# A rotary step from one projection, with its halves exchanged by a transfer

### What does this kernel compute?

```python
def _rotate_half(x):
    d = x.shape[-1] // 2
    return jnp.concatenate([-x[..., d:], x[..., :d]], axis=-1)
...
q = q * cos + _rotate_half(q) * sin
k = k * cos + _rotate_half(k) * sin
scores = jnp.einsum('bhsd,bhtd->bhst', q, k) / jnp.sqrt(jnp.float32(D))
causal = jnp.triu(jnp.full((S, S), -jnp.inf, dtype=jnp.float32), k=1)
probs = jax.nn.softmax((scores + causal[None, None]).astype(jnp.float32), axis=-1)
out = jnp.einsum('bhst,bhtd->bhsd', probs, v)
```

### What was edited?

For pairs 1 to 7 the rotary step projects once. The rows of weights and of the tables are ordered so that the two halves of a rotary pair lie on neighbouring partitions. In its slot VectorE multiplies the projection by sine into an SBUF tile (RA); SyncE exchanges neighbouring partitions of it by two transfers (RSW); one slot later VectorE multiplies the projection in PSUM by cosine, and three slots after the first it subtracts RSW. The steps stand in other slots. The projections have PSUM bank 0 for themselves; the other works share a ring of three banks. The stacks of the first half of the tokens wait for fewer scores, and transfers are issued in order of slots. ScalarE, not VectorE, copies the rows of maxima, between the two exponentials of a slot. Pair 0, ahead of the loop, keeps both projections.

```diff
-WORK_BANKS, FIRST_WORK_BANKS = 4, 3
-HIGH_LAG = 2
-WB = P + HD
-WCOLS = PAIRS * WB
+WORK_BANKS, RING_BANKS = 4, 3
+SWAP_LAG = 3
+HIGH_LAG = SWAP_LAG + 1
+FIRST_COLS = 2 * P
+WCOLS = (PAIRS + 1) * P
...
-ROPE_SLOTS = (0, 3, 9, 13, 15, 19, 21, 23)
+FIRST_ROPE_SLOTS = (0, 4, 8, 12, 15, 18, 21, 24)
+ROPE_SLOTS = (-6, -1, 4, 8, 12, 16, 20, 24)
...
+STACK_SLOTS = (17, 29, 34, 38)
+HALF_THROUGH = max(u for u, (c, k) in enumerate(UNIT) if k < S // P // 2) + 1
...
-    for swapped in range(2):
-        if rope_of_slot(w, swapped):
-            k, pair = rope_of_slot(w, swapped)
-            second.append(("rope", 2 * k + swapped, 2 * pair))
+    if rope_of_slot(w, 0):
+        k, pair = rope_of_slot(w, 0)
+        second.append(("rope", k, 2 * pair))
...
+BANKS, _ring = [], 0
+for _kind, _a, _e, _ in ALL_WORKS:
+    if _kind == "rope" and _e:
+        BANKS.append(0)
+    else:
+        BANKS.append(1 + _ring % RING_BANKS)
+        _ring += 1
...
-                    sp.wait_ge(scores_ready, 2 * ((pair_ - 1) * SLOTS + (slot + 1) * UNITS))
+                    sp.wait_ge(scores_ready, 2 * ((pair_ - 1) * SLOTS + slot * UNITS + (UNITS if half else HALF_THROUGH)))
...
+            def exchange(k, pair_):
+
+                m = (pair_ - 1) * ROPES + k
+                sp.wait_ge(rope_halves, m + 1)
+                for row in range(2):
+                    sp.dma_start(RSW[row:P:2, :], RA[1 - row:P:2, :]).then_inc(halves_exchanged, 16)
+
+            def slot(w):
+
+                first, second = WORKS[w]
+                for kind, a, e, _ in second:
+                    if kind == "mrow":
+                        mrow(e, a)
+                    elif kind == "rope":
+                        exchange(a, e // 2)
+                pair_, at = divmod(w, SLOTS)
+                if pair_ + 1 < PAIRS and at in STACK_SLOTS:
+                    stack(pair_ + 1, *divmod(STACK_SLOTS.index(at), 2))
...
+            def rotate(k, pair_, bank):
+
+                c, m = ROPE_PARTS[k][1], (pair_ - 1) * ROPES + k
+                v.wait_ge(rope_ready, 2 * ROPES + m + 1)
+                v.tensor_tensor(RA[:, :], WK[:, bank, :], SIN[:, c * CH:(c + 1) * CH], ALU.mult).then_inc(rope_halves, 1)
+
+            def times_cosine(k, pair_, bank):
+
+                c, m = ROPE_PARTS[k][1], (pair_ - 1) * ROPES + k
+                v.wait_ge(rope_halves, m + 1)
+                v.tensor_tensor(WK[:, bank, :], WK[:, bank, :], COS[:, c * CH:(c + 1) * CH], ALU.mult)\
+                    .then_inc(rope_scaled, 1)
+
+            def add_halves(k, pair_, bank):
+
+                m = (pair_ - 1) * ROPES + k
+                rb = RB0 if pair_ == 1 else RB
+                v.wait_ge(rope_scaled, m + 1)
+                v.wait_ge(low_ready, m + ROPES - (RB_BUFS - 1))
+                v.wait_ge(halves_exchanged, 32 * (m + 1))
+                v.tensor_tensor(rb[:, k % RB_BUFS, :], WK[:, bank, :], RSW[:, :], ALU.subtract).then_inc(rope_summed, 1)
...
                 first, second = WORKS[w]
                 works(first)
+                if rope_of_slot(w, 1):
+                    times_cosine(*rope_of_slot(w, 1), 0)
+                if rope_of_slot(w, SWAP_LAG):
+                    add_halves(*rope_of_slot(w, SWAP_LAG), 0)
                 works(second)
...
+            def mrow_copy(c, n, e):
+
+                act.wait_ge(mrow_ready, chunk(e, c) + 1)
+                act.wait_ge(mrow_stacked[c % 2], 32 * e + 16 * (c // 2))
+                act.activation(MT[:, c % 2, :], WK[0:4, bank_of(n), 0:P], ACT.Copy, scale=-1.0 / MSHIFT)\
+                    .then_inc(mt_copied, 1)
...
-                    probs(w + LAG)
+                    probs(w + LAG, (0,))
+                for kind, a, e, n in WORKS[w][1]:
+                    if kind == "mrow":
+                        mrow_copy(a, n, e)
+                if w + LAG < TOTAL:
+                    probs(w + LAG, (1,))
```

More of the change, by code:

```diff
@@ L66 @@
 FIRST_TRANSPOSES = TOTAL - 1 + TURN_LAG
-ROPE_SLOTS = (0, 3, 9, 13, 15, 19, 21, 23)
+FIRST_ROPE_SLOTS = (0, 4, 8, 12, 15, 18, 21, 24)
+ROPE_SLOTS = (-6, -1, 4, 8, 12, 16, 20, 24)
+ROPE_AT = {pair * SLOTS + at: (k, pair + 1) for pair in range(PAIRS - 1)
+           for k, at in enumerate(ROPE_SLOTS if pair else FIRST_ROPE_SLOTS)}
+STACK_SLOTS = (17, 29, 34, 38)
+HALF_THROUGH = max(u for u, (c, k) in enumerate(UNIT) if k < S // P // 2) + 1
 ROPE_PARTS = ((0, 0), (0, 1), (1, 0), (1, 1), (0, 2), (0, 3), (1, 2), (1, 3))
@@ L86, in rope_of_slot @@
 def rope_of_slot(w, lag):
[L88 to L91, removed]
+    return ROPE_AT.get(w - lag)
 def pieces_of_slot(w):
@@ L134 @@
 ALL_WORKS += [use for places in WORKS for place in places for use in place]
-RING = [0] + [1 + (len(PROLOGUE) + j) % FIRST_WORK_BANKS for j in range(FIRST_WORK_BANKS)]
 FFN_ADDED, _seen = {}, 0
@@ L141 @@
         _seen += _kind == "ffn"
-BANKS = [1 + n % FIRST_WORK_BANKS if n < len(PROLOGUE) else RING[(n - len(PROLOGUE)) % WORK_BANKS]
-         for *_, n in ALL_WORKS]
+BANKS, _ring = [], 0
[5 more added lines that the diff above has]
+        _ring += 1
 SCORES_AFTER = (12, 16, 20)
@@ L177, in build @@
         WQ = sb("WQ", [P, WCOLS])
[L178 to L181, removed]
+        RA = sb("RA", [P, CH])
+        RSW = sb("RSW", [P, CH])
+        WQH = sb("WQH", [P, WCOLS], F16)
+        WQL = sb("WQL", [P, WCOLS], F16)
+        WKH = sb("WKH", [P, WCOLS], F16)
+        WKL = sb("WKL", [P, WCOLS], F16)
         GGH = sb("GGH", [P, PAIRS * D], F16)
@@ L252, in build @@
         G32 = XN[:, 0:PAIRS, :].rearrange("p t d -> p (t d)")
-        LAST_BANKS = [WK[:, bank, :] for bank in BANKS[-4:]]
+        LAST_BANKS = [WK[:, bank, :] for bank in [0] + BANKS[-3:]]
         E4 = (ST[:, 0, :], ST[:, 1, :], LAST_BANKS[0], LAST_BANKS[2])
@@ L291, in build @@
         rope_product, rope_swapped = sem("rope_product"), sem("rope_swapped")
+        rope_halves, rope_scaled, rope_summed = sem("rope_halves"), sem("rope_scaled"), sem("rope_summed")
+        halves_exchanged = sem("halves_exchanged")
         high_ready, low_ready = sem("high_ready"), sem("low_ready")
@@ L318, in build, with other_blocks @@
         block = ctx.enter_context(nc.Block())
[L320 to L327, removed]
         def first_block(w):
-            return w[:, 0:WB]
+            return w[:, 0:FIRST_COLS]
+        def other_blocks(w):
+            return w[:, FIRST_COLS:]
         def bank_of(n):
@@ L355, in bank_read @@
             if kind == "rope":
-                return rope_product, e // 2 * (2 * ROPES) + a + 1
+                return (rope_summed, (e // 2 - 1) * ROPES + a + 1) if e else (rope_product, a + 1)
             if kind == "max":
@@ L384, in _ @@
                 sp.dma_start(SIN[:, cs], sinT[:, cs]).then_inc(t_in[half], 16)
-            sp.dma_start(WQ[:, WB:], wqT[:, WB:]).then_inc(w_in[1], 16)
+            sp.dma_start(other_blocks(WQ), other_blocks(wqT)).then_inc(w_in[1], 16)
             for half in range(2):
-                sp.dma_start(WKU[half * L:half * L + L, WB:], wkT[:, WB:]).then_inc(w_in[2], 16)
+                sp.dma_start(other_blocks(WKU)[half * L:half * L + L, :], other_blocks(wkT)).then_inc(w_in[2], 16)
             sp.dma_start(CO[:, :], cols).then_inc(rest_in, 16)
@@ L436, in _ @@
             mrow(0, 2)
[L438 to L453, removed]
+            def exchange(k, pair_):
[13 more added lines that the diff above has]
+                    stack(pair_ + 1, *divmod(STACK_SLOTS.index(at), 2))
+            for w in range(TOTAL):
+                slot(w)
             for n in range(CYCLES * NCH):
@@ L576, in w @@
                 def w(t):
-                    at = (2 * block_ + swapped) * P
+                    at = (block_ + 1 if block_ else swapped) * P
                     return t[:, at:at + P]
@@ L748, in work @@
                         pe.wait_ge(w_low, 2)
-                    rope(*ROPE_PARTS[a // 2], n, e // 2, a % 2)
+                    rope(*ROPE_PARTS[a], n, e // 2)
                 elif kind == "mrow":
@@ L792, in _ @@
             for n, (kind, a) in enumerate(PROLOGUE):
-                if n >= FIRST_WORK_BANKS:
-                    was, b = PROLOGUE[n - FIRST_WORK_BANKS]
+                if n >= RING_BANKS:
+                    was, b = PROLOGUE[n - RING_BANKS]
                     pe.wait_ge({"rope": rope_product, "max": piece_done, "mrow": mt_copied}[was], b + 1)
@@ L955, in rest_max @@
                 v.wait_ge(w_in[k + 1], 16 + 16 * k)
-                last = v.tensor_reduce(AM[:, 6 + k:7 + k], (WQ, WKU)[k][:, WB:], AX.X, ALU.max, apply_absolute_value=True)
+                last = v.tensor_reduce(AM[:, 6 + k:7 + k], other_blocks((WQ, WKU)[k]), AX.X, ALU.max, apply_absolute_value=True)
                 if k:
@@ L989, in first_low @@
                 v.wait_ge(w0_high, k + 1)
[L990 to L994, removed]
+                v.scalar_tensor_tensor(out=first_block(lo), in0=first_block(raw), scalar=IV[:, 2 * k:2 * k + 1],
```

(53 more changed lines are left out.)

### What did one profiled run look like?

How to read it: one execution, slowest core, us unless ns; L and a number is a source line. 1 busy time by engine, 2 the same in 40 slices (tenths; PEclk the granted TensorE clock), 3 DMA queues, 4 the chain that set the end, 5 groups by cost and what they waited for, 6 DMA issues and landing times.

```text
span 802.4 us, 24533 instructions
## 1 busy us (share of the span) xinstructions
PE 760.3 (95%) x9962; PEld 503.7 (63%) x9962; DVE 663.1 (83%) x1620; ACT 493.7 (62%) x857; POOL 618.6 (77%) x521
## 2 busy tenths in 40 slices
PE   4678999999999999999999999999999999999877
PEld 2334666766676667666776667666766667676534
DVE  7959898888988899888878897989888987774684
ACT  6755666566666667566656665666656566666654
POOL 1176989789987989798878988798979988988200
PEclk9959999999999999999999999999999999999999
DMA  8351011301031011301120102201130113000224
GB/s 247 88 123 36 2 41 42 81 2 42 9 72 44 6 37 42 80 2 42 42 63 19 41 2 57 66 3 41 42 81 3 41 41 81 2 3 2 55 52 105
DMA packets 25808, 37.70 MB, mean 47 GB/s; under 512 B 5472, under 2 KB 11232, under 8 KB 25696
## 3 DMA queue, kind: packets, MB, share of 16 engines
q1 hardware_dynamic: 25696, 36.13, 18.8%
HBM read 6.69 MB, written 1.05 MB: 10 GB/s over the span
## 4 chain that ended last, share of the span: by engine, by line
PE 70%; DVE 20%; issue 5%; ACT 4%; POOL 1%; DMA 0%; ACTq 0%; DVEq 0%; POOLq 0%
PE ST L614 12%; PE ST L615 12%; PE WK L592 11%; PE OO L634 7%; PE OO L636 7%; PE OO L632 7%; DVE MP L1102 5%; DVE WK L1098 2%; DVE WK L1151 2%; DVE XN L1154 2%; DVE XN L1159 1%; PE ST L618 1%; PE WK L644 1%; PE WK L580 1%; PE WK L582 1%
## 5 line engine op out<-in xcount | busy, mean ns | idle before, releaser
L1404 ACT ACTIVATE PR<-ST,SX 128x512 f32<-128x512 f32 (+3 forms) x640 | 378.3, 620 | 207.3 <-PE ST L615 129.2
L1593 POOL TENSOR_TENSOR PL<-PR 128x1024 f16<-128x1024 f32 x192 | 362.4, 1896 | 66.7 <-ACT PR L1404 66.0
L1102 DVE TENSOR_REDUCE MP<-WK 128x1 f32<-128x512 f32 x384 | 259.9, 685 | 63.1 <-PE WK L592 61.4
L632 PE MATMUL OO<-LS,PR 128*128 128x65 f16 x2176 | 230.6, 192 | 0.4 <-POOL PL L1598 0.2
L634 PE MATMUL OO<-LS,PR 128*128 128x64 f16 x2176 | 230.2, 193 | 0.0
L636 PE MATMUL OO<-LS,PL 128*128 128x65 f16 x2176 | 229.7, 192 | 0.0
L614 PE MATMUL ST<-QS,KK 128*128 128x512 f16 (+3 forms) x640 | 222.4, 348 | 2.2 <-ACT PR L1404 0.3
L592 PE MATMUL WK<-KK,QS 128*128 128x512 f16 (+3 forms) x640 | 222.6, 351 | 1.8 <-DVE MP L1102 1.1
L615 PE MATMUL ST<-QM,KL 65*128 65x512 f16 (+3 forms) x640 | 223.5, 349 | 0.0
L632 PEld LDWEIGHTS OO<-LS,PR 128*128 128x128 bf16 x2176 | 201.7, 97 | 27.7 <-POOL PL L1598 0.6
L634 PEld LDWEIGHTS OO<-LS,PR 128*128 128x128 bf16 x2176 | 200.1, 97 | 23.1
(11 more groups left out here) (257 smaller groups left out, 886.8 us busy)
## 6 DMA issues: line engine op xcount, KB each, us to landing
KK<-SG SPq DMA_DIRECT2D x62, 128.0 KB, 2.4
QS<-SG SPq DMA_DIRECT2D x60, 128.0 KB, 2.3
QM<-SG SPq DMA_DIRECT2D x30, 128.0 KB, 2.4
KL<-SG SPq DMA_DIRECT2D x30, 128.0 KB, 2.3
SG<-COS SPq DMA_DIRECT2D x16, 128.0 KB, 2.3
X<-x SPq DMA_DIRECT2D x4, 256.0 KB, 4.2
COS<-cosT SPq DMA_DIRECT2D x2, 512.0 KB, 7.0
SIN<-sinT SPq DMA_DIRECT2D x2, 512.0 KB, 10.7
```

The costliest lines, as they stand in the source:

```text
L632: pe.matmul(o, PH[:, b, j, ts], LS[:, k0 + j, 0:L + 1], start=(k0 + j + t == 0), stop=False, skip_group_check=True)
L1102: v.tensor_reduce(best, WK[:, bank_of(n), 0:w], AX.X, ALU.max).then_inc(piece_done, 1)
L1404: act.activation(PR[:, g % PBUF, j, n0:CH], ST[:, scores_bank(g, j), n0:CH], ACT.Exp, scale=SX[:, min(g // (2 * UNITS), 1):min(g // (2 * U ...
L1593: pool.tensor_tensor(PL[:, b, :, :], PR[:, b, :, :], PH[:, b, :, :], ALU.subtract).then_inc(low_probs, 2)
```

### How long did it take before?

| what | value |
|---|---|
| time, median of three | 804.57 us (804.47 to 805.87) |
| the profiled execution's own time | 804.16 us |
| its span in the profile | 802.4 us |
| TensorE (PE) busy | 760.3 us, 95% |
| VectorE (DVE) busy | 663.1 us, 83% |
| GpSimd (POOL) busy | 618.6 us, 77% |
| ScalarE (ACT) busy | 493.7 us, 62% |
| chain that ended last | PE 70%, DVE 20%, issue 5%, ACT 4%, POOL 1% |
| a 128 KB transfer from SG to QS, issue to landing | 2.3 us median |

### What did the forecast say?

The prediction took TensorE to bound the loop: 30.8 us of removed matmuls, less about a third given back, leaves 20 us, plus perhaps 1 us before the loop, for 784 us, range 773 to 797.

### What happened to the run time?

Run time went down by 3.0%.

| what | before | after |
|---|---|---|
| time, median | 805.22 us (804.47 to 807.05) | 781.43 us (780.6 to 782.68) |
| ratio to before, 95% interval | | 0.9704 (0.9682 to 0.9726) |
| the profiled execution's span | 802.4 us | 780.3 us |

The change makes the kernel 23.8 us faster, which is 3.0%. The page of the kernel after: busy time of each engine (share of the span, instructions), transfers, and the chain that ended last by engine.

The account below looks back on a forecast made before the run.

Parts of the forecast that it names:

- All of it lies on TensorE's path: In the loop over head pairs, 140 removed matmuls at 0.22 us would free 30.8 us, all on TensorE's path.
- The size, 30.8 us less a third: In the loop, about a third of 30.8 us goes back to GpSimd and waits behind the exchange, leaving 20 us.
- GpSimd's busy time: In the loop GpSimd loses no work: its 73.02 us must fit in about 77.6 us, or 94%.
- The forecast's warning: The last stretch, without rotary steps, has GpSimd busy 68.07 of 77 us and is hardly shorter, so not all fits.
- About 1 us ahead of the loop: Before the loop, preparing half as many rotary weight columns may save 1 us.
- VectorE's relief of 2.2 us a pair: In the loop VectorE loses the copy of the maxima, 0.27 us eight times a pair, which ScalarE can take.
- The late exchange: In the loop, late transfers stall VectorE; TensorE loses 0.8 us in 56 steps, 45 us, ending at 818; slower: 0.09.

### Why was the prediction right, and where it was wrong?

**The main cause of the outcome is the 140 rotary matmuls taken off TensorE.** With the matmuls put back into the changed kernel it took 808.5 us against 781.4, 27.1 us of their 30.2; all else that the change does then cost 3.6 us against the kernel before (804.9 us in those runs). How much of such a cut comes back depends on a second holder, ScalarE's wait for VectorE's rotary sum. In the kernel before, cutting 84 of the matmuls (18.1 us) with nothing else changed gave 2.0 us; with ScalarE's float16 copy of the sum moved one slot later as well, they gave 8.2. The changed kernel makes this copy later too; that its gain needs this is argued from the kernel before, and wasn't tried in it.

**The time: right.** Forecast 784 us in 773 to 797; measured 781.43. As the parts behind this one show, that was in part luck.

**"All of it lies on TensorE's path": right for the kernel after, wrong as a reading of the kernel before.** The prediction took the removed matmuls' 30.8 us to be time on TensorE's path, because they stand packed in the chain of waits. This is the step that failed. Packed matmuls in a chain show that TensorE is busy there; they don't show that nothing stands close behind. The trace had the second holder in sight: from 150 to 650 us ScalarE's copy waited 38.6 us for VectorE's addition, at each of its 48 copies, in front of the exponentials that free TensorE's banks. The line of the copy in the kernel before, and its chain around one such place (start us, us, what):

```profile
L1395 ACT ACTIVATE SG<-XN 128x512 f16<-128x512 f32 x48 | 30.2, 630 | 38.6 <-DVE XN L1154 38.6
```

```profile
509.89 0.70 DVE XN L1154
...
510.69 0.04 ACT SG L1395
...
511.23 0.47 ACT PR L1404
...
511.83 0.38 PE ST L614
```

VectorE's sum (XN) releases ScalarE's copy (SG), behind it comes the exponential (PR), and only then TensorE's next scores (ST). The prediction counted ScalarE by its busy 51 of 82 us and passed over the wait. As the Trainium skill has it (PSUM — Partial Sum Buffer, "Engine vs sequencer instructions"), ScalarE's queue is strictly first in, first out; the trace agrees, since the exponential started only behind the copy. With the copy one slot later, and nothing else, the kernel before took 800.19 us (ratio 0.9928), the wait being 0.4 us. The change cuts this wait too, to 6.9 us in the same stretch, by setting the copy a slot behind the sum. The prediction priced none of this, so that one edit moved both was luck.

**The size, 30.8 us less a third: right in sum, wrong in where the third goes.** The removed matmuls come to 140 x 0.216 = 30.2 us. Cut at VectorE's normalisations, of 23.75 us that the trace got shorter 4.36 lie ahead of the end of the first chunk of 512 queries; the loop from there on returned 19.4 us, close to the 20 forecast. Putting the matmuls back took 26.9 us of loop time, so the rest of the change costs the loop 7.5 us. The forecast put the rest down to GpSimd and the exchange. GpSimd's busy time rose to 76.10 of 82 us, 93%, much as computed, and still head pairs 3, 5 and 6 of the eight (0 to 7) returned 4.32, 4.26 and 5.63 us for 4.3, 4.3 and 5.6 us of matmuls: it shows no loss there. The forecast's warning, that the last stretch without rotary steps is hardly shorter, came from a window of 77 us that isn't a pair: cut by heads, the last pair took 71.71 us before and the others 83.03 to 89.41. Of the missing 10.8 us, 6.9 are in pair 0. TensorE's waits there in the kernel after, from 66 to 125 us and then from 132 to 137 us (who for whom: us, times, longest), and busy time around the latter (PE, PEld, DVE, ACT, POOL, clock):

```profile
PE WK L590 <- DVE ACC L1187: 1.7, 2, 0.9
PE WK L594 <- DVE ACC L1187: 1.5, 2, 0.8
```

```profile
PE WK L602 <- DVE MP L1109: 2.1, 2, 1.8
```

```profile
132.00:137.00 5.00, 2.65 (x34) 1.65 (x33) 4.93 (x11) 2.27 (x5) 3.64 (x2) 0.97 0.11 25
137.00:141.00 4.00, 4.00 (x43) 2.96 (x42) 1.77 (x5) 0.69 (x1) 1.77 (x1) 0.61 0.00 0
```

Two things stand here. In pair 0 the last rotary steps come only three slots apart, and their one bank is free when the subtraction (L1187), three slots behind, has read it: four projections wait for it, 3.2 us in all. This wait is missing in the later pairs, whose steps are at least four slots apart. And two preparations of the output weights on VectorE, 1.81 and 1.63 us long, stand in the loop. TensorE, with three banks for its other works in place of four, waits up to 1.8 us for VectorE's reduction and is busy for 2.65 of 5 us; then the granted clock of the next 4 us is 0.61, and matmuls of 512 columns come 0.43 us apart in place of 0.22. From 136.84 to 140.10 us the clock is 0.50, which costs an estimated 1.6 us. Before, the same preparations left it at a clock of 1.00. In the run with the matmuls put back the same waits stand in pair 0 and the clock after them stays at 1.00; there pair 0 lost 4.7 us beyond the matmuls that moved into it. So most of pair 0's loss is waits, and the clock is the smaller part. That the one bank and the ring of three make the difference is argued from the waits, and wasn't tried. Of the other 3.9 us, 1.2 were a stack of queries and keys that stood in the queue behind an exchange: with the stack ahead of it, pairs 2 and 4 took 0.54 and 0.63 us less. The rest stays open.

**About 1 us ahead of the loop: mis-sized, it was 4.4.** The prediction gave 1 us for preparing half as many rotary weight columns. The first chunk ended at 67.59 us against 71.95; in the profiles of all four kernels with the smaller weights (the changed one and three variants) it ended at 66.4 to 67.6, in the four with the larger at 71.7 to 74.2. The chain of waits from 23 to 40 us, before and then after (start us, us, what):

```profile
23.01 1.55 DVE AM L956
...
27.35 1.56 DVE AM L956
...
33.39 1.98 ACT WKH L1482 x2
35.37 1.86 ACT WQH L1482 x2
...
38.44 1.40 ACT WQ L1487
```

```profile
23.78 1.08 DVE AM L966
...
27.66 1.10 DVE AM L966
...
33.27 1.04 ACT WKH L1518
34.31 0.93 ACT WQH L1518
...
36.09 1.03 ACT WQ L1522
```

Fewer weight columns take 0.9 us off VectorE's maxima and 2.2 us off ScalarE's rounding, all of it on the chain. The last microsecond or so comes with a higher clock, 0.90 against 0.64 from 40 to 50 us; that it comes from it isn't shown. So the clock of the kernel before isn't full from the end of the second slice on, as stated with its profile: it is 0.57 from 40 to 60 us.

**VectorE's relief of 2.2 us a pair: worth nothing that was measured.** The prediction counted on the copies of the rows of maxima leaving VectorE. With the copies of the maxima back on VectorE the kernel took 782.52 us, ratio 0.9707 against 0.9704. **The late exchange: didn't happen.** The strongest way to the other side was that the exchange comes late, banks run out, and TensorE loses about 0.8 us in each of 56 steps. The transfers landed in 2.0 us, and VectorE had no idle time before its subtraction; the only stand behind them was ScalarE's, 3.0 us in three waits for a stack queued after an exchange. A loss of that size did come at the four steps of pair 0 told above, through their one bank and not through the exchange.

### What carries over to other kernels?

Before pricing work taken off the busiest engine, look for the waits that are nearly as long, above all a short copy that sits in front of critical work in an in-order queue; here 18.1 us of matmuls bought 2 us with that wait and 8 us without it. When two limits stand level, test them two by two: each alone looks small. And cut the loop by its natural period: pairs that return the removed work in full point to the one that doesn't. A run with the removed work put back, cut the same way, tells what the rest of the change costs; here it was 7.5 us of the loop.

### What did the runs show of the hardware?

An exchange of neighbouring partitions, two transfers of 128 KB that each take every second partition, landed in 2.0 us at median, no slower than the 2.3 us of stacks of contiguous partitions. The Trainium skill (SBUF — State Buffer, "The DMA setup-cost knee") gives about 2 us as each transfer's roughly fixed cost; these rows, at or little above it, agree.

In the changed kernel a stretch of 5 us in which TensorE was busy for 2.65 us was followed by 3.3 us at a granted clock of 0.50, the lower of its levels of 1.2 and 2.4 GHz. In the run with the matmuls put back the same waits, again with 2.65 us busy in 5, were followed by 4 us at 1.00. The stretch and the 4 us behind it in that run (PE, PEld, DVE, ACT, POOL, clock):

```profile
135.64:140.64 5.00, 2.65 (x34) 1.63 (x33) 4.93 (x11) 2.26 (x5) 3.63 (x2) 1.00 0.10 23
140.48:144.48 4.00, 4.00 (x49) 2.63 (x50) 2.84 (x6) 1.38 (x2) 1.89 (x1) 1.00 0.00 0
```

So this one stretch doesn't by itself say whether the clock falls, and no run here shows what else decided it.
